# Ternary feed-forward weights made by GpSimd in 27 thirds, and graph attention's elu in two VectorE passes

### What does this kernel compute?

```python
def gat_layer(x, adj, W, a_self, a_neigh, b):      # two layers, 4 graphs, 8 heads of 32
    feat = einsum('nf,hfo->hno', x, W)
    e = (feat . a_self)[:, :, None] + (feat . a_neigh)[:, None, :]
    e = leaky_relu(e, 0.2) + MASK_VAL * (1.0 - adj)
    alpha = softmax(e, axis=-1)
    out = einsum('hnm,hmo->hno', alpha, feat) + b
    return elu(concat_heads(out))

def ternary_quant(w):
    s = mean(abs(w))
    return clip(round(w / s), -1.0, 1.0) * s

def ffn(x, w1, w3, w2):                            # 256 -> 682 -> 256
    g = silu(x @ ternary_quant(w1).T) * (x @ ternary_quant(w3).T)
    return g @ ternary_quant(w2).T

x = layernorm(x + linear_attention(x))
x = layernorm(x + gat(ctx_512, x))                 # x is the adjacency
x = layernorm(x + ffn(x))
x = layernorm(x + causal_attention(x))
x = layernorm(x + latent_cross_attention(x, ctx_512))
x = layernorm(x + mixture_of_8_experts(x))
```

### What does the change do?

The nine ternary steps leave VectorE. GpSimd does each in three thirds, one in each of the turns 4 to 30: `w < -s/2` as a tensor_scalar, `w > s/2` as a tensor_scalar, and their difference as a tensor_tensor. Elu was max(v, 0) and min(v, 0) on VectorE, exp on ScalarE, and their sum less 1 on VectorE. It becomes min(v, 0) on VectorE, exp on ScalarE, less 1 on GpSimd, and max(v, that) on VectorE, which reads the PSUM bank a second time; so the bank is given back by `b_h` instead of `b_m`, and the last pass stands one turn later. Ten of the folds stand in other turns.

```diff
--- before.py
+++ after.py
@@ -68,10 +68,10 @@
 
 
 FOLDS = {33: (0, "g", 0, 4), 34: (0, "g", 1, 5), 36: (0, "b", 0, 5), 37: (0, "b", 1, 5), 38: (0, "b", 2, 5),
-         39: (0, "b", 3, 5), 40: (0, "c", 0, 6), 41: (0, "c", 1, 6), 43: (0, "c", 2, 4), 44: (0, "c", 3, 4),
-         47: (1, "g", 0, 4), 48: (1, "g", 1, 5), 50: (1, "b", 0, 5), 51: (1, "b", 1, 5), 52: (1, "b", 2, 5),
-         53: (1, "b", 3, 5), 60: (1, "c", 0, 7), 61: (1, "c", 1, 7), 64: (1, "c", 2, 0), 65: (1, "c", 3, 0)}
-TERNARY_STEPS = {12 + 2 * n: (n // 3, n % 3) for n in range(9)}
+         39: (0, "b", 3, 5), 40: (0, "c", 0, 6), 41: (0, "c", 1, 6), 46: (0, "c", 2, 4), 47: (0, "c", 3, 4),
+         49: (1, "g", 0, 4), 50: (1, "g", 1, 5), 52: (1, "b", 0, 5), 53: (1, "b", 1, 5), 54: (1, "b", 2, 5),
+         55: (1, "b", 3, 5), 60: (1, "c", 0, 7), 61: (1, "c", 1, 7), 64: (1, "c", 2, 0), 65: (1, "c", 3, 0)}
+TERNARY_THIRDS = {4 + n: (n // 3, n % 3) for n in range(27)}
 NEG = -1e30
 
 
@@ -186,7 +186,7 @@
         sel_r = carve(RA, 4160, 2 * GH, P, rows=TR)
         nl = carve(A1, 6208, 2, 512)
         eb, pb, ptb = carve(A1, 7232, 2, 512), carve(A1, 8256, 4, 512), [carve(A0, a, 4, 512) for a in (0, 6144)]
-        g_v, g_m = carve(A1, 11328, 2, D), carve(A1, 11840, 2, D)
+        g_m = carve(A1, 11840, 2, D)
         nmax_b, sum_b = carve(A1, 12352, 4, 2), carve(A1, 12360, 4, 2)
         trow = [carve(R1, 512 * i, PT, rows=TR) for i in range(2)]
         abs_w = carve(MW, 4608, HC * D)
@@ -246,7 +246,7 @@
         wg_done, ft_ps, ft_done, tr_ps, tr_done, trow_done, b_z = (
             sem("b_" + n) for n in "wg ft_ps ft tr_ps tr trow z".split())
         b_lr, b_e, b_exp, b_rec, b_norm = (sem("b_" + n) for n in "lr e exp rec norm".split())
-        b_pt, b_ev, b_av, b_m, b_em, b_h = (sem("b_" + n) for n in "pt ev av m em h".split())
+        b_pt, b_ev, b_av, b_m, b_em, b_em1, b_h = (sem("b_" + n) for n in "pt ev av m em em1 h".split())
 
         sum_ps, sums_done, abs_done, quant = (sem("c_" + n) for n in "sum_ps sums abs quant".split())
         h1_ps, c_silu, c_g, c_hi, c_lo = (sem("c_" + n) for n in "h_ps silu g hi lo".split())
@@ -522,7 +522,7 @@
             def gat_mix(f):
 
                 lp, g, j = f // 4, f // 2 % 2, f % 2
-                ps = claim(4 + 2 * g + j, (b_m, f + 1))
+                ps = claim(4 + 2 * g + j, (b_h, f + 1))
                 pe.wait_ge(b_ev, 4 * f + 4)
                 for mt in range(2):
                     for u in range(4):
@@ -1432,6 +1432,9 @@
                 dve.scalar_tensor_tensor(rest, bank[feature_bank(lp, TPP)][64:TR, :], -1.0, rest.bitcast(F32), ALU.mult, ALU.subtract)\
                    .then_inc(trow_done, 1)
 
+            def node_bias(lp, g):
+                return gbias[:, 2 * (lp // 2) + g:2 * (lp // 2) + g + 1]
+
             def stage_b():
                 for k in range(GN + 10):
                     if k % 16 == 12 and k // 16 < 3:
@@ -1464,17 +1467,14 @@
                         dve.wait_ge(b_av, f + 1)
                         if f >= 2:
                             dve.wait_ge(b_h, f - 1)
-                        ps = bank[4 + 2 * g + j][:, 0:S]
-                        bias = gbias[:, 2 * (lp // 2) + g:2 * (lp // 2) + g + 1]
-                        dve.tensor_scalar(g_v[:, j, :], ps, bias, 0.0, ALU.add, ALU.max)
-                        dve.tensor_scalar(g_m[:, j, :], ps, bias, 0.0, ALU.add, ALU.min).then_inc(b_m, 1)
-                    f = (k - 12) // 4
-                    if k >= 12 and (k - 12) % 4 == 0 and f < GN // 4:
+                        dve.tensor_scalar(g_m[:, j, :], bank[4 + 2 * g + j][:, 0:S], node_bias(lp, g), 0.0, ALU.add, ALU.min)\
+                           .then_inc(b_m, 1)
+                    f = (k - 12) // 4 if k == GN + 8 else (k - 13) // 4
+                    if (k >= 13 and (k - 13) % 4 == 0 and f < GN // 4 - 1) or k == GN + 8:
                         lp, g, j = f // 4, f // 2 % 2, f % 2
-                        dve.wait_ge(b_em, f + 1)
-                        dve.wait_ge(b_m, f + 1)
-                        dve.scalar_tensor_tensor(ht[lp % 2][:, g, j * S:(j + 1) * S], g_m[:, j, :], -1.0, g_v[:, j, :],
-                                                 ALU.add, ALU.add).then_inc(b_h, 1)
+                        dve.wait_ge(b_em1, f + 1)
+                        dve.scalar_tensor_tensor(ht[lp % 2][:, g, j * S:(j + 1) * S], bank[4 + 2 * g + j][:, 0:S],
+                                                 node_bias(lp, g), g_m[:, j, :], ALU.add, ALU.max).then_inc(b_h, 1)
                     if k == GN + 3:
                         x_rest(0, (4, 5))
                     if k == 0:
@@ -1489,8 +1489,6 @@
                         norm_stats(0, 1)
                     if k == 12:
                         norm_scale(0, 1)
-                    if k in TERNARY_STEPS:
-                        ternary_weights(*TERNARY_STEPS[k])
                     if k in (48 + 10, 48 + 11):
                         residual(1, 0, k - 58)
                     if k in (48 + 12, 48 + 13):
@@ -1503,25 +1501,8 @@
                 for dst, f in ((half_scale, 0.5), (neg_half, -0.5), (full_scale, 1.0)):
                     last = dve.tensor_scalar(dst[:], bank[3][:, 0:3], f / (HID * D), None, ALU.mult)
                 last.then_inc(sums_done, 1)
-
-            def ternary_weights(i, part):
-
-                n = raw[i].shape[1] // 3
-                a, b = part * n, (part + 1) * n
-                if part == 0:
-                    if i == 0:
-                        dve.tensor_tensor(out_scale[:], full_scale[:, 1:2], full_scale[:, 2:3], ALU.mult)
-                k = 3 * i + part
-                if k == 4:
-                    dve.wait_ge(casts_ready, 1)
-                if k == 8:
-                    dve.wait_ge(quant, 1)
-                under = below[k // 4 % 2][:, k % 4 * n:(k % 4 + 1) * n]
-                link(dve.tensor_scalar(under, raw[i][:, a:b], neg_half[:, i:i + 1], 1.0, ALU.is_lt, ALU.mult))
-                last = dve.scalar_tensor_tensor(carve(ternary, 2 * HP * i, 3 * n)[:, a:b], raw[i][:, a:b],
-                                                half_scale[:, i:i + 1], under, ALU.is_gt, ALU.subtract)
-                if part == 2:
-                    last.then_inc(quant, 1)
+                dve.wait_ge(sums_done, 1)
+                dve.tensor_tensor(out_scale[:], full_scale[:, 1:2], full_scale[:, 2:3], ALU.mult)
 
             def context_rope():
                 dve.wait_ge(ld["ctxr"], 16)
@@ -1914,6 +1895,30 @@
             pool.tensor_copy(sel_r[:], sel[:]).then_inc(casts_ready, 1)
             inverse_std(0, 0)
 
+            def negative_part(f):
+                pool.wait_ge(b_em, f + 1)
+                pool.tensor_scalar(g_m[:, f % 2, :], g_m[:, f % 2, :], 1.0, None, ALU.subtract).then_inc(b_em1, 1)
+
+            def ternary_third(k, third):
+
+                i, part = k // 3, k % 3
+                n = raw[i].shape[1] // 3
+                a, b = part * n, (part + 1) * n
+                under = below[k // 4 % 2][:, k % 4 * n:(k % 4 + 1) * n]
+                to = carve(ternary, 2 * HP * i, 3 * n)[:, a:b]
+                if third == 0:
+                    if k == 0:
+                        pool.wait_ge(sums_done, 1)
+                    if k == 8:
+                        pool.wait_ge(quant, 1)
+                    pool.tensor_scalar(under, raw[i][:, a:b], neg_half[:, i:i + 1], 1.0, ALU.is_lt, ALU.mult)
+                elif third == 1:
+                    link(pool.tensor_scalar(to, raw[i][:, a:b], half_scale[:, i:i + 1], 1.0, ALU.is_gt, ALU.mult))
+                else:
+                    last = pool.tensor_tensor(to, to.bitcast(F32), under, ALU.subtract)
+                    if part == 2:
+                        last.then_inc(quant, 1)
+
             for k in range(GN + 3):
                 n = k - 2
                 if 0 <= n < GN:
@@ -1922,10 +1927,16 @@
                         w = pb[:, n % 4, s * S:(s + 1) * S]
                         last = pool.tensor_scalar(w, w, sum_b[:, n % 4, s:s + 1], 1.0, ALU.mult, ALU.mult)
                     last.then_inc(b_norm, 1)
+                if k in TERNARY_THIRDS:
+                    ternary_third(*TERNARY_THIRDS[k])
+                if k >= 12 and k % 4 == 0:
+                    negative_part(k // 4 - 3)
                 if k == 10:
                     inverse_std(0, 1)
                 if k == 48 + 13:
                     inverse_std(1, 0)
+            for f in (GN // 4 - 2, GN // 4 - 1):
+                negative_part(f)
             inverse_std(1, 1)
 
             pool.wait_ge(x_ready, 2 * TILES)
```

### Where does the old version spend its time?

One profiled execution on the slowest core, in us unless ns is written; L12 is line 12 of the kernel. 1 busy time (PEld: TensorE's weight loads), 2 busy tenths in 40 slices (PEclk: granted clock), 3 DMA queues, 4 the chain that ended last, 5 costly groups with the idle time before them and its releaser, 6 DMA issues.

```text
span 665.9 us, 13417 instructions
## 1 busy us (share of the span) xinstructions
PE 598.5 (90%) x4374; PEld 477.5 (72%) x4374; DVE 489.2 (73%) x1523; ACT 396.6 (60%) x1176; POOL 276.4 (42%) x468
## 2 busy tenths in 40 slices
PE   6998779999788997779878799999999999999994
PEld 2576557888666775556657677888777888888883
DVE  1788999878967767696887687878786675555556
ACT  1387677878825447987987554664655654333221
POOL 2526556656621103554874753443464223222002
PEclk9999789999979998998989899999999999999997
DMA  8700002530030013000000000000001111000001
GB/s 241 254 1 2 1 2 63 176 111 1 2 157 1 2 38 152 1 1 1 2 1 2 2 0 2 1 1 1 2 2 48 48 49 49 0 1 1 1 0 64
DMA packets 7690, 24.83 MB, mean 37 GB/s; under 512 B 2141, under 2 KB 3101, under 8 KB 7005
## 3 DMA queue, kind: packets, MB, share of 16 engines
q1 hardware_dynamic: 7621, 23.97, 11.3%
HBM read 22.92 MB, written 1.05 MB: 36 GB/s over the span
## 4 chain that ended last, share of the span: by engine, by line
PE 64%; DVE 17%; ACT 10%; issue 6%; POOL 2%; DMA 1%; DVEq 0%; POOLq 0%; SPq 0%; ACTq 0%
PE bank L913 12%; PE bank L360 10%; PE bank L926 6%; PE bank L840 4%; PE bank L800 3%; PE bank L816 3%; PE bank L856 3%; ACT A L1184 3%; DVE A L1451 2%; PE bank L401 2%; PE bank L585 2%; PE bank L530 2%; PE bank L667 2%; DVE A L1460 2%; DVE stat L1324 1%
## 5 line engine op out<-in xcount | busy, mean ns | idle before, releaser
L360 PE MATMUL bank<-ident,A 128*128 128x128 f32 x864 | 125.6, 284 | 24.1 <-POOL A L1923 13.2
L360 PEld LDWEIGHTS bank<-ident,A 128*128 128x128 f32 x864 | 100.4, 147 | 43.0 <-POOL A L1923 19.7
L1923 POOL TENSOR_SCALAR A<-A 128x256 f32<-128x256 f32 x128 | 83.6, 664 | 61.2 <-DVE A L1442 59.5
L1206 ACT ACTIVATE A<-bank,A 128x256 f32<-128x256 f32 x128 | 59.2, 474 | 52.2 <-DVE A L1704 52.2
L1942 POOL TENSOR_SCALAR A<-A 128x256 f32<-128x256 f32 x128 | 59.1, 478 | 70.7 <-DVE A L1698 70.5
L1942 POOL TENSOR_SCALAR A<-A,sum_d 128x128 f32<-128x128 f32 (+1 forms) x128 | 58.7, 476 | 52.9 <-DVE sum_d L1664 52.8
L913 PE MATMUL bank<-RF 128*128 128x512 f32 x288 | 67.7, 391 | 0.0
L1059 ACT ACTIVATE A<-A 128x256 f32<-128x256 f32 x128 | 63.8, 503 | 0.5 <-DVE A L1451 0.4
L913 PEld LDWEIGHTS bank<-RF 128*128 128x128 f32 x288 | 53.3, 188 | 10.6
L1792 DVE TENSOR_TENSOR A<-A,bank 128x512 f32<-128x512 f32 x32 | 21.9, 688 | 52.9 <-ACT A L1258 28.0
L1258 ACT ACTIVATE A<-bank 128x512 f32<-128x512 f32 x32 | 19.1, 600 | 69.7 <-PE bank L913 69.7
(11 more groups left out here) (185 smaller groups left out, 1471.3 us busy)
## 6 DMA issues: line engine op xcount, KB each, us to landing
MW<-moe_dram SPq DMA_DIRECT2D x8, 768.0 KB, 4.5
MW<-ffn_dram SPq DMA_DIRECT2D x3, 768.0 KB, 17.8
MW<-m_q_dram SPq DMA_DIRECT2D x2, 1024.0 KB, 8.4
MW<-m_o_dram SPq DMA_DIRECT2D x1, 2048.0 KB, 8.1
MW<-m_kcq_dram SPq DMA_DIRECT2D x2, 768.0 KB, 7.6
XT<-x_t_dram SPq DMA_DIRECT2D x2, 512.0 KB, 5.3
X<-x_dram SPq DMA_DIRECT2D x1, 1024.0 KB, 15.0
WEa<-c_sel_dram SPq DMA_DIRECT2D x1, 832.0 KB
```

Of the source, the lines that this page charges most:

```text
L360: return pe.transpose(dst, src, ident[:])
L1206: last = act.activation(pe_[:, n % 6, s * S:(s + 1) * S], bank[n % 3][:, s * S:(s + 1) * S], ACT.Exp, bias=nmax_e[:, n % 6, s:s + 1], accu ...
L1923: last = pool.tensor_scalar(w, w, sum_b[:, n % 4, s:s + 1], 1.0, ALU.mult, ALU.mult)
```

### How long did it take before?

| What | us |
|---|---|
| median of 3 runs (lowest, highest) | 668.29 (667.4, 671.69) |
| the profiled execution, its own time | 667.68 |
| its span | 665.9 |
| busy: PE, DVE, ACT, POOL | 598.5, 489.2, 396.6, 276.4 |
| ternary passes on DVE (L1520, L1521), one | 0.476, 0.752 |
| first and last ternary pass start | 71.1, 109.3 |
| elu passes on DVE (L1469, L1470, L1476), median of one | 0.477, 0.476, 0.459 |
| inverse deviation on POOL (L1878, L1879), one | 0.290, 1.009 |
| first fold product on PE (L623, turn 33) starts | 118.6 |
| load of m_qr into MW, median from issue to landing | 4.3 |

### Faster or slower?

New time over old: 1.0383, so slower.

The changed kernel takes 693.18 us (median of 4 runs, 692.5 to 698.38) beside 668.2 us before, a ratio of 1.0383 with a 95% interval of 1.035 to 1.0416: about 25 us slower. The profiled execution has a span of 690.7 us, 24.8 us longer than the span before. VectorE's busy time fell from 489.2 to 480.0 us, GpSimd's rose from 276.4 to 332.4 us.

The account below looks back on a forecast made before the run. The prediction took GpSimd to bound graph attention's turns 4 to 30 in place of VectorE. Its sum was 668.3 + 8 + 2 - 2 - 2, rounded down a little to 673.5 us, range 664.5 to 682.

Parts of the forecast that it names:

- GpSimd take over as the limit of turns 4 to 30: Graph attention's turns 4 to 30: the ternary passes need 5 to 11 us more than GpSimd has room for.
- VectorE's gain turn into idle time: Same turns: 11.1 us of ternary passes and about 0.4 us per elu block leave VectorE, which then idles.
- the delay is not given back: After graph attention's turns: the delay reaches the stretch of the latent-weight folds, 140 to 165 us, where TensorE has no slack.
- the price of a pass: Ternary tensor_scalar of 512 elements on GpSimd: double the 256-element pass of 0.478 to 0.664 us, so 0.95 to 1.3 us.
- The term for all nine ninths: Ternary work on GpSimd in turns 4 to 30: 3.2 to 3.9 us a ninth, 29 to 35 us for all nine.
- The room for them: GpSimd's 63.6 us of turns 4 to 30, less divisions, inverse deviations and negative parts: 23.7 us left, 2.6 a ninth.
- the prediction's loss in these turns: Turns 4 to 30: 8 us added to the kernel time, from ternary passes 5 to 11 us over GpSimd's room.
- The strongest other way: GpSimd's 512-element pass costs say 0.6 us, a ninth 2.5 us and fits; kernel about 662 us; no chance of its own.
- The negative part of elu: GpSimd's short elu pass: five of them in turns 4 to 30 take about 2.6 us.
- the folds waiting on their weights: Near turn 33: the fold's first weights load only after the last ternary third, an estimated 2 us more.
- The gain of the shorter elu in the later turns: Later turns: shorter elu takes 2 us off the kernel time.
- The 2 us of slack between the engines: Between the engines: about 2 us of slack, set against the delay and subtracted in the sum.

### Why was the prediction wrong?

**The cause of the result.** The ternary passes take 51.0 us on GpSimd where VectorE needed 11.1, and GpSimd's turns 4 to 30 stretch from 63.6 to 86.6 us. A tensor_scalar pass of a comparison and a multiplication on 512 elements takes 2.00 us there undisturbed. With both comparisons replaced by multiplications (which scales the weights and no longer makes them ternary), on the same tiles, it took 0.69 us and the kernel 672.85 instead of 693.18 us, beside 667.42 and 668.2 for the kernel before in the same sets of runs. So some 20 of the 25 us are the price of that form of instruction. It is not the comparison as such: a subtraction with a multiplication took the same 2.00 us, a comparison alone 1.57 and a multiplication alone 1.57. With the ternary thirds moved and elu left as it was, the kernel took 685.02 us (682.14 to 692.28); with the new elu alone, 663.6; both beside 667.42.

**What held.** The prediction was a loss of 5 us, 673.5 us, with a time within 1% of the old one as the likeliest outcome; the loss was 25 us. The direction held. The prediction had GpSimd take over as the limit of turns 4 to 30 and VectorE's gain turn into idle time. The trace shows just that: from 70 to 113 us GpSimd is busy 42.39 of 43 us and VectorE 26.51, where VectorE was busy 42.46 before. It also held that the delay is not given back: 23.0 us are lost by turn 31, 24.8 at the end.

**The step that failed: the price of a pass.** The prediction doubled the division of 256 elements, 0.478 us undisturbed and 0.664 in this stage, to 0.95 to 1.3 us for a ternary pass of 512. That scaled the length and forgot the operation. The division is a multiplication by a scalar and then by 1.0, and that one form is fast: 0.69 us at 512 elements, 0.9 ns for a further element. Comparison with multiplication costs 3.4 ns for a further element. The term for all nine ninths was 29 to 35 us and measured 51.0. The room for them in the 63.6 us was put at 23.7 us and came to 27.8, as the divisions of these turns took 0.56 us each (30.2 us for 54) instead of 0.664, and the negative parts 4.3 us instead of 2.6; 51.0 - 27.8 = 23.2 us is what was lost. With multiplications the 27 thirds took 28.5 us, the turns 68.1 and the kernel 672.85, where 673.5 was predicted. That this is so near is in part luck: the prediction's loss in these turns was 8 us, and with multiplications it was 4.5.

The Trainium skill, "GPSIMD Engine Reference", section "Engine selection", calls one-input elementwise work on GpSimd roughly line-rate and two-input work about 2x slower than on VectorE. The two-input part agrees: the difference takes 1.3 us where VectorE's 512-element tensor_tensor takes 0.69. The one-input part agrees roughly for two multiplications (0.69 us, beside 0.476 for VectorE's comparison and multiplication of the same size) and not for the ternary tests: 2.00 us on GpSimd and 0.476 on VectorE, 4.2 times as long. The measurement decides.

**The strongest other way** had a pass of 512 cost little more than one of 256, say 0.6 us, and the kernel end near 662 us. A pass of two multiplications came near that undisturbed, 0.69 us, but was often held up to 1.13; even so the kernel stayed at 672.85. For the comparison its 0.6 us was wrong by a factor of three.

**The negative part of elu** was put at about half a microsecond (2.6 us for five), as though it were a division. It took 0.85 us, being a lone subtraction. Five of them are 4.3 us in turns 4 to 30, and with the old elu back, and so without them, the turns took 81.9 instead of 86.6 us. VectorE waited 25.9 us for this pass between 50 and 150 us; most of that would not be a cost of its own, as GpSimd was the limit anyway; no run took the two apart.

**Two small terms of the sum.** An estimated 2 us for the folds waiting on their weights did not appear in the changed kernel: the first fold product starts at 142.85 us right behind the edge sums, with no wait for the load. The wait was not unreal. With multiplications in place of the comparisons, where TensorE came to the folds at full clock, it was there, 1.2 us for one of the loads of the folds' weights (waits between 118 and 130 us):

```profile
PE bank L623 <- DMA MW<-m_kr_dram: 1.2, 1, 1.2
```

What turned up in its place in the changed kernel was the clock. TensorE had been waiting for GpSimd's divisions (busy 30.69 of 43 us from 70 to 113) and its granted clock was down; it stood at 0.50, the lower level of 1.2 GHz, in all of 138 to 156 us, over the first folds. Busy time by stretch of the changed kernel (clock in the column PEclk):

```profile
core 0: us, PE busy (x) PEld busy (x) DVE busy (x) ACT busy (x) POOL busy (x), PEclk, DMA share, GB/s
131.00:138.00 7.00, 3.33 (x18) 2.63 (x16) 6.44 (x26) 3.83 (x12) 6.91 (x8) 0.74 0.00 0
138.00:144.00 6.00, 5.39 (x32) 3.39 (x32) 3.12 (x11) 2.61 (x9) 4.72 (x9) 0.50 0.79 189
144.00:150.00 6.00, 6.00 (x35) 5.66 (x34) 2.38 (x10) 3.01 (x10) 1.88 (x3) 0.50 1.00 328
150.00:156.00 6.00, 6.00 (x30) 5.86 (x29) 2.94 (x12) 3.74 (x11) 3.08 (x6) 0.50 0.52 141
```

Before, the same folds ran at 1.00, and one group of 16 products took 1.57 us instead of 2.82 (before, then after):

```profile
118.57 1.57 PE L623 MATMUL bank<-MW 64*96 64x64 f32 x16
...
142.85 2.82 PE L623 MATMUL bank<-MW 64*96 64x64 f32 x16
```

From turn 31 to the feed-forward the changed kernel needs 83.7 us for 81.4, although the new elu should have made this part shorter. With the comparisons in halves the clock was back at 1.00 from 146 us and the same part took 78.0 us; with multiplications it was at 1.00 from turn 31 to 185 us, over the first folds too, and the part took 80.5 us; with the thirds moved and the old elu it was at 0.50 for the first 20 us and the part took 86.5 us. That the clock makes this difference fits these traces, but no run held it fixed.

The gain of the shorter elu in the later turns was put at 2 us. Over the whole kernel it is 4 to 5 us when the ternary weights stay on VectorE: 663.6 beside 667.42 us, ratio 0.9925 (0.989 to 0.9959). That run also has the folds in their new turns, and which of the two brings how much was not separated. The 2 us of slack between the engines were not measured by any run. In the changed kernel the two parts of the change work against each other: alone they give 0.9925 and 1.027, which multiply to 1.019, and together they give 1.038. That is some 12 us more. The likely reading is that the elu's gain is a relief of VectorE, worth little while GpSimd is the limit (up to 5 us), and that its pass on GpSimd then costs time (4.7 us in turns 4 to 30). The rest stays open; the four runs with the thirds alone lie 10 us apart.

### What carries over to other kernels?

A duration from a trace prices the form it was measured on, the pair of operations included, not only engine, instruction name and size. Before work goes to GpSimd, look for a row with the same two operations. Here the trace before had none: even its slowest GpSimd pass of 512 elements, a tensor_tensor of 1.28 us, would have put the 27 thirds at 34.6 us, and they took 51.0. Where such a row is missing, the price is unknown, and a short run of that one pass tells more than any scaling. And when an engine in the middle of a pipeline has nearly half of its time free (GpSimd was busy 23.67 of 43 us), fill that with less than what is free. Here the half-microsecond divisions and the short pass of elu stood behind passes of 2 us in GpSimd's queue, and TensorE and VectorE waited for them.

### What did the runs show of the hardware?

GpSimd's tensor_scalar of f32 with a scalar from memory, undisturbed, 128 partitions and 512 elements: mult and mult 0.69 us; a single mult or a single is_lt 1.57 us; is_lt and mult, is_gt and mult, or subtract and mult 2.00 us. The fp32r output of L1916 costs no more than the f32 output of L1914. With 256 elements: mult and mult 0.47, a single subtract by a constant 0.85, is_lt and mult 1.14 us. Two multiplications run more than twice as fast as one at 512 elements: the second multiplication by 1.0 looks like wasted work in the division, and by these runs it would be what makes it fast. The division itself was not run without it.

The same passes also come with 0.43 us more (2.00 and 2.44; 0.69 and 1.13), about the length of one VectorE masked minimum (0.41 us), an instruction with two inputs in SBUF. VectorE's pass is longer at times too. This is VectorE's timeline in the changed kernel (start us, us), where the masked minimum took 0.68 us while a division ran on GpSimd:

```profile
93.15 0.68 DVE L1454 CUSTOM_DVE_ANT_0 A<-A 128x256 f32<-128x256 f32 x1
93.76 0.08 DVE L1454 DVE_READ_ACCUMULATOR2_ANT A<- 128x1 f32 x1
93.76 0.41 DVE L1454 CUSTOM_DVE_ANT_0 A<-A 128x256 f32<-128x256 f32 x1
```

Its mean over the kernel rose from 419 to 458 ns. The Trainium skill, "SBUF — State Buffer", section "Who interferes with whom", says that a VectorE instruction with two SBUF inputs contends with a GpSimd instruction that reads SBUF, and calls the contention for their shared ports an exclusive lock. The steps of 0.43 us agree with that, and so do the divisions, which took 0.56 us each in turns 4 to 30 with VectorE busy 57.7 of 86.6 us, and 0.65 before with VectorE busy 61.1 of 63.6; no run here took the two apart.
